# Per-batch tails in the last three phases of a fused graph layer and attention: placed by tables of their own, the last one in two halves of columns

### Which function is being tuned?

```python
x = x + gnn(layernorm(x), adj)             # relu(x W_upd + mean over neighbours + bias)
sx = einsum('bsh,ndh->bnsd', x, hl_w) + hl_b
q, k, v = ...                              # q: 4 experts for each of 4 heads
att = softmax(q k * d**0.5 + causal)
qkv = where(pad, 0, att @ v)
gs = softmax(qkv_of_all_experts . gate_w + gate_b)
mixed = sum over experts of qkv * gs
# from here on the kernel's "tail" of a batch
resid = sx[arange(nh), arange(nh)]
fx = layernorm(mixed + resid, ln_g, ln_b)
hx = where(fx == 0, 0, relu(where(fx == 0, 0, fx @ fc1.T + fc1_b))) 
hx = where(fx == 0, 0, hx @ fc2.T + fc2_b)
fout = layernorm(hx + fx, fn_g, fn_b)
fg = softmax(fout @ fgate_w.T)
out = x + fout * fg
```

### What was edited?

The last three phases get tables of their own. `NEAR` serves `v = 15`, which holds the tails of batches 12 (tail a) and 13 (tail b). `ENDING` serves `v = 16`, which holds the tail of batch 14 (tail b) beside the last heads; batch 15 is gated and mixed there in two parts, heads 0 to 2 and head 3. `FINAL` serves `v = 17`, which holds the tail of batch 15 alone, as tail c (row blocks 0 and 1, 256 columns) and tail d (row blocks 2 and 3). These two read `mixed` directly, and the store of batch 15 becomes two stores. The products of a tail run on GpSimd except in the final phase; before, they ran on VectorE in both of the last two phases. Tail b takes its tiles from buffers of the preparation that are idle by then, tails c and d from `PT`. The ring of mixed values has 2 places for 4. Iterations up to `v = 14` keep their tables (`STEADY`).

In the diff below several tables, the change of widths from `G16` to `t.groups`, and the split of the gating into `gate` and `weigh` by range of heads are cut.

```diff
-X2_RING, MIX_RING = 8, 4
+X2_RING, MIX_RING = 8, 2
...
+NEAR_VECTOR_AT = {
+    "stats": (0, 6), "upd0": (0, 6), "upd1": (1, 0), "agg0": (1, 0), "agg1": (1, 3), "x2": (1, 4), "stats2": (1, 9),
+    "nz": (3, 2), "gate": (2, 15), "gate2": (3, 3), "y": (0, 6), "xc": (0, 12), "var": (0, 14), "xs": (1, 0),
+    "nzf": (1, 10), "y2": (1, 15), "mean2": (2, 2), "xc2": (2, 3), "var2": (2, 10), "xs2": (2, 15), "head": (3, 8),
+    "head2": (3, 9), "out": (3, 15), "y_b": (0, 10), "xc_b": (0, 14), "var_b": (1, 1), "xs_b": (1, 5),
+    "nzf_b": (1, 11), "y2_b": (2, 5), "mean2_b": (2, 7), "xc2_b": (2, 8), "var2_b": (2, 15), "xs2_b": (3, 3),
+    "head_b": (3, 11), "head2_b": (3, 13), "out_b": (3, 15),
+}
...
+END_USES = [
+    ("mT", 0, 2, 0), ("nat0", 0, 4, 1), ("nat1", 0, 5, 0), ("L", 0, 7, 1), ("LT", 0, 15, 1), ("L", 1, 4, 0),
+    ("nat0", 1, 6, 1), ("nat1", 1, 7, 0), ("LT", 1, 9, 1), ("mT", 1, 10, 0), ("fxT_b", 1, 11, 0), ("h1T_b", 2, 0, 0),
+    ("mT", 2, 1, 0), ("h2_b", 2, 3, 1), ("L", 2, 5, 0), ("LT", 2, 6, 1), ("nat0", 2, 7, 0), ("nat1", 2, 9, 0),
+    ("nat0", 3, 0, 0), ("foT_b", 3, 0, 0), ("nat1", 3, 2, 1), ("L", 3, 3, 1), ("LT", 3, 5, 0), ("mT", 3, 9, 0),
+    ("fg_b", 3, 11, 0),
+]
+
+END_CHUNK_SLOT = [3, 3, 3, 5, 5, 6, 8, 8, 8, 10, 12]
+
+END_AV_SLOT = [10, 16, 19, 19]
+
+END_VECTOR_AT = {
+    "gate_a": (1, 12), "gate2_a": (2, 4), "gate_b": (3, 5), "gate2_b": (3, 5), "y_b": (0, 6), "xc_b": (0, 12),
+    "var_b": (0, 15), "xs_b": (1, 1), "nzf_b": (1, 15), "y2_b": (2, 5), "mean2_b": (2, 9), "xc2_b": (2, 10),
+    "var2_b": (2, 13), "xs2_b": (2, 15), "head_b": (3, 5), "head2_b": (3, 14), "out_b": (3, 14),
+}
+
+END_SCALAR_AT = {'lex_a': (2, 3), 'lex_b': (2, 13), 'sq_b': (0, 15), 'sq2_b': (2, 9), 'fex_b': (3, 12)}
+
+END_POOL_AT = {
...
+FIN_VECTOR_AT = {
+    "y": (0, 5), "xc": (0, 8), "var": (0, 10), "xs": (1, 0), "nzf": (1, 7), "y2": (2, 2), "mean2": (2, 2),
+    "xc2": (2, 2), "var2": (2, 12), "xs2": (2, 13), "head": (3, 7), "head2": (3, 11), "out": (3, 11), "y_b": (0, 8),
+    "xc_b": (0, 10), "var_b": (1, 4), "xs_b": (1, 4), "nzf_b": (1, 15), "y2_b": (2, 2), "mean2_b": (2, 8),
+    "xc2_b": (2, 8), "var2_b": (2, 14), "xs2_b": (3, 0), "head_b": (3, 14), "head2_b": (3, 14), "out_b": (3, 14),
+}
...
+LAST_PARTS = (range(0, 3), range(3, 4))
...
+STEADY = Order(USES, CHUNK_SLOT, AV_SLOT, ADD_SLOT, VECTOR_AT, SCALAR_AT, POOL_AT)
+NEAR = Order(NEAR_USES, CHUNK_SLOT, AV_SLOT, ADD_SLOT, NEAR_VECTOR_AT, NEAR_SCALAR_AT, NEAR_POOL_AT)
+ENDING = Order(END_USES, END_CHUNK_SLOT, END_AV_SLOT, END_ADD_SLOT, END_VECTOR_AT, END_SCALAR_AT, END_POOL_AT)
+FINAL = Order(FIN_USES, [], [], 0, FIN_VECTOR_AT, FIN_SCALAR_AT, FIN_POOL_AT)
...
-        self.tail = TAIL_LAG <= v < B + TAIL_LAG
+        self.tail = TAIL_LAG <= v < B
+        self.near = v == B - 1
         self.resid = v + 1 < NH
         self.ending = v >= B
-        self.pair = v == B + 1
-        self.uses = [(n, k) for n, k, _, _ in USES if self.has(n, k)]
+        self.last = v == B
+        self.final = v == B + 1
+        self.order = FINAL if self.final else ENDING if self.ending else NEAR if self.near else STEADY
...
-            return self.pair
+            return self.near or self.ending
...
-def tails(ph, v, a, b):
-
-    return ([(a, v - TAIL_LAG)] if ph.tail else []) + ([(b, v - TAIL_LAG + 1)] if ph.pair else [])
+def tails(ph, v, a, b, c, d):
+
+    if ph.final:
+        return [(c, v - 2), (d, v - 2)]
+    return ([(a, v - TAIL_LAG)] if ph.tail else []) + ([(b, v - 2)] if ph.near or ph.last else [])
...
-        squares = sb("squares", [P, 2, NH * C * (D + 1)])
-        tail_a = Tail(0, sem, lambda name, width: sb(name, [P, width])[:], squares[:, 0])
-        spare = PT[:].rearrange("p a w -> p (a w)")
-        taken = [0]
-
-        def from_spare(name, width):
-            taken[0] += width
-            return spare[:, taken[0] - width:taken[0]]
-
-        tail_b = Tail(B - 1, sem, from_spare, squares[:, 1])
+        squares = sb("squares", [P, 3, NH * C * (D + 1)])
+        free_early = [[adj_both[:].rearrange("p a w -> p (a w)"), 0]]
+        free_early += [[t[:].rearrange("p c f -> p (c f)"), 0] for t in (upd, agg, xin, xn)]
+        free_late = [[PT[:].rearrange("p a w -> p (a w)"), 0]]
+
+        def placed_in(free):
+            def tile(name, width):
+                at = next(f for f in free if f[1] + width <= f[0].shape[1])
+                at[1] += width
+                return at[0][:, at[1] - width:at[1]]
+            return tile
+
+        tail_a = Tail("a", 0, sem, lambda name, width: sb(name, [P, width])[:], squares[:, 0])
+        tail_b = Tail("b", B - 3, sem, placed_in(free_early), squares[:, 1], second=True)
+        tail_c = Tail("c", B - 1, sem, placed_in(free_late), squares[:, 2, 0:G16 // 2 * (D + 1)], c0=0, chunks=C // 2)
+        tail_d = Tail("d", B - 1, sem, placed_in(free_late), squares[:, 2, G16 // 2 * (D + 1):], second=True, c0=C // 2, chunks=C // 2)
+        all_tails = (tail_a, tail_b, tail_c, tail_d)
...
-                    if k == 3 and ph.prev:
+                    if k == 3 and ph.prev and not ph.ending:
...
+        def on_pool(ph, t):
+
+            return not ph.final
...
+                def mix_last(b, at):
+
+                    for part, heads in enumerate(LAST_PARTS):
+                        if at == ph.order.vector["gate_" + "ab"[part]]:
+                            if part == 0:
+                                dve.wait_ge(x_pool.sem, x_pool.after(b - 1, "mixed3"))
+                            gate(x_last, part, heads, 1 + part)
+                        if at == ph.order.vector["gate2_" + "ab"[part]]:
+                            weigh(x_last, part, heads, x_act.after(b + part, "lex"))
+                            for n in heads:
+                                mix_head(dve, b, n, x_last, part)
...
-                        for name in steps if ph.ending else ():
+                        for name in () if on_pool(ph, t) else steps:
...
+                        if ph.final:
+                            dve.wait_ge(x_pool.sem, x_pool.after(b, "mixed3"))
+                            values = mixed[:].rearrange("p c n d -> p (c n d)")
+                        else:
+                            dve.wait_ge(mix_kept, (b + 1) * 16)
+                            values = slot(mixring)
+                        step("y", nc.vector.tensor_tensor(t.y.rearrange("p g d -> p (g d)"), values[:, t.cols],
+                                                          resid[:].rearrange("p c n d -> p (c n d)")[:, t.cols], ALU.add))
                         mean("")
-                    if at == VECTOR_AT["xc"]:
...
```

More of the change, by code:

```diff
@@ new lines, with __init__ @@
+FIN_SCALAR_AT = {
+    "sq": (0, 12), "sq2": (2, 1), "fex": (3, 2), "sq_b": (1, 9), "sq2_b": (2, 10), "fex_b": (3, 5),
+}
+FIN_POOL_AT = {
+    "trs": (0, 1), "g": (0, 9), "fx": (2, 0), "h1m": (2, 4), "trs2": (2, 9), "g2": (2, 14), "fo": (2, 14),
+    "fmul": (3, 14), "trs_b": (0, 8), "g_b": (1, 0), "fx_b": (1, 2), "h1m_b": (1, 14), "trs2_b": (2, 12),
+    "g2_b": (3, 3), "fo_b": (3, 5), "fmul_b": (3, 14),
+}
+END_ADD_SLOT = 13
+LAST_PARTS = (range(0, 3), range(3, 4))
+class Order:
+    def __init__(self, uses, chunk, av, add, vector, scalar, pool):
+        self.uses, self.chunk, self.av, self.add = uses, chunk, av, add
+        self.vector, self.scalar, self.pool = vector, scalar, pool
+        self.bank = {(name, k): bank for name, k, _, bank in uses}
@@ L672, in tail @@
                 for step in ("g", "fx", "h1m", "g2", "fo", "fmul"):
-                    if at == POOL_AT[step] and not ph.ending:
+                    if at == ph.order.pool[t.use(step)] and on_pool(ph, t):
                         product(pool, ph, v, t, b, step)
@@ L740, in transposes @@
                 def transposes(dst, src, full):
-                    for c in range(C):
+                    for c in range(src.shape[1]):
                         mm = nc.tensor.transpose(dst[:, c * P:c * P + P], src[:, c, :], ident[:])
@@ L745, in side @@
                 def side(k, s):
-                    for name, uk, us, _ in USES:
+                    for name, uk, us, _ in ph.order.uses:
                         if (uk, us) != (k, s) or not ph.has(name, k):
@@ L866, in tail_use @@
                         dst, full = shared(t.use(name), k)
-                        for c in range(C):
+                        for c in range(t.chunks):
                             mm = nc.tensor.matmul(dst[:, c * P:c * P + P], t.h1m[:, c * P:c * P + P], fc2_s[:],
@@ L893, in body @@
                                     maxima(v, k, pos)
-                        for t, at in enumerate(AV_SLOT):
+                        for t, at in enumerate(ph.order.av):
                             lag = 2 + at // SLOTS
@@ L1006, in body @@
                         at = (k, s)
[L1007 removed]
+                        if ph.prep and at == ph.order.scalar["xn"]:
                             normalise(v + 1, xin, "")
[L1009 removed]
```

(49 more changed lines are left out.)

240 lines of the change are left out of this document (119 added, 121 removed), and 11 rows, old and new, of tables (NEAR_POOL_AT, NEAR_USES).

### Where does the old version spend its time?

The page is one execution under the profiler, slowest core; times in us unless marked ns, Lnnn a source line. Parts: engine busy times, 40 slices in busy tenths (PEclk is TensorE's granted clock), DMA queues, the critical chain, the costliest instruction groups (busy, mean ns, idle before and its releaser), DMA issues.

```text
span 1170.0 us, 33450 instructions
## 1 busy us (share of the span) xinstructions
PE 1053.2 (90%) x10397; PEld 646.9 (55%) x10464; DVE 907.8 (78%) x2525; ACT 649.3 (55%) x1458; POOL 612.3 (52%) x547
## 2 busy tenths in 40 slices
PE   6689999999999999999999999999999999989632
PEld 3345555565656556565656556565656565555312
DVE  3476676788888888888888888888888888877565
ACT  2236565565666575565666666665656666545310
POOL 3012251655557474756557474746557474738311
PEclk9689999999999999999999999999999999999855
DMA  3343334233243334243243334242342332320000
GB/s 116 85 119 81 113 84 120 70 90 108 79 124 86 105 84 123 62 114 89 79 124 88 103 86 121 68 123 75 79 125 87 104 88 75 85 80 21 5 18 18
DMA packets 81901, 102.45 MB, mean 88 GB/s; under 512 B 11700, under 2 KB 61364, under 8 KB 81844
## 3 DMA queue, kind: packets, MB, share of 16 engines
q1 hardware_dynamic: 81844, 101.72, 31.4%
HBM read 63.41 MB, written 23.07 MB: 74 GB/s over the span
## 4 chain that ended last, share of the span: by engine, by line
PE 59%; DVE 19%; issue 10%; ACT 5%; POOL 4%; DVEq 1%; DMA 1%; SPq 1%; ACTq 0%; POOLq 0%
PE O L735 10%; PE MX L703 7%; PE SH L797 7%; PE ST L720 7%; PE SH L825 5%; PE SH L778 3%; PE ST L723 3%; PE SH L770 3%; PE SH L814 3%; PE SH L742 2%; DVE bst L1085 2%; DVE masked L1075 2%; DVE qlo L1154 2%; PE SH L841 1%; PE SH L868 1%
## 5 line engine op out<-in xcount | busy, mean ns | idle before, releaser
L922 ACT ACTIVATE PT<-ST 128x512 f32<-128x512 f32 (+1 forms) x704 | 362.3, 559 | 99.9 <-PE ST L723 98.3
L1075 DVE CUSTOM_DVE_ANT_0 masked<-MX,maskrow 128x512 bf16<-128x512 f32 (+1 forms) x512 | 308.6, 620 | 62.1 <-PE MX L703 32.6
L571 POOL TENSOR_TENSOR psum<-PT 128x768 f32<-128x768 f32 x128 | 231.3, 1827 | 169.2 <-ACT PT L922 150.4
L703 PE MATMUL MX<-KT,QT 96*128 96x256 f16 (+3 forms) x1024 | 240.1, 304 | 19.0 <-DVE mx L1075 13.1
L720 PE MATMUL ST<-QT,KT 98*128 98x512 f16 (+1 forms) x704 | 234.4, 365 | 6.4 <-DMA QT<-mlo 1.5
L723 PE MATMUL ST<-masknegT,identb 128*128 128x128 bf16 x702 | 171.6, 244 | 0.0
L735 PE MATMUL O<-PT,V 128*32 128x512 f32 (+3 forms) x2048 | 167.5, 439 | 0.9 <-ACT PT L922 0.7
L1080 DVE TENSOR_REDUCE mx<-MX 128x2 f32<-128x512 f32 (+1 forms) x192 | 131.6, 685 | 38.4 <-PE MX L709 31.2
L703 PEld LDWEIGHTS MX<-KT,QT 96*128 96x128 f16 x1024 | 89.1, 99 | 119.3 <-DVE mx L1075 61.0
L638 POOL TENSOR_TENSOR trs<-tvs,mhalf 128x16 f32<-128x16 f32 x30 | 87.3, 2908 | 98.0 <-DVE tvs L1224 98.0
L720 PEld LDWEIGHTS ST<-QT,KT 98*128 98x128 f16 x704 | 69.5, 99 | 95.2 <-ACT PT L922 38.8
(11 more groups left out here) (186 smaller groups left out, 1757.1 us busy)
## 6 DMA issues: line engine op xcount, KB each, us to landing
QT<-q_scratch SPq DMA_DIRECT2D x128, 256.0 KB, 4.1
adj_i<-adj SPq DMA_DIRECT2D x16, 1024.0 KB, 7.7
q_scratch<-qhi SPq DMA_DIRECT2D x64, 128.0 KB
q_scratch<-qlo SPq DMA_DIRECT2D x64, 128.0 KB
mrep<-nonzero_scratch SPq DMA_DIRECT2D x64, 128.0 KB
xin<-x SPq DMA_DIRECT2D x16, 256.0 KB, 4.3
x2ring<-x SPq DMA_DIRECT2D x16, 256.0 KB, 4.3
KT<-khi SPq DMA_DIRECT2D x128, 32.0 KB, 3.2
```

What stands on the lines that cost most here:

```text
L571: pool.tensor_tensor(psum[:, e0:e0 + ne], first, second, ALU.add).then_inc(added, 1)
L703: mm = nc.tensor.matmul(MX[:, mx_bank(n, pos), i * w:i * w + w], QT[0:96, n, e0 + i, P * c:P * c + P], KT[0:96, n, 0:w], start=(i == 0), s ...
L922: nc.scalar.activation(PT[:, n % 2, a:a + ne * w], ST[:, (11 * n + c) % 2, 0:ne * w], ACT.Exp, scale=SCALE).then_inc(exp_done, 1)
L1075: nc.vector.tensor_tensor_reduce(out=masked[:, mx_bank(n, pos), 0:w], in0=MX[:, mx_bank(n, pos), 0:w], in1=maskrow[:, S - w:S], scale=1.0, ...
```

### What were the times without the change?

| what | value |
|---|---|
| median of 3 runs | 1170.78 us |
| profiled execution | 1171.85 us |
| its span in the trace | 1170.0 us |
| PE, DVE, ACT, POOL busy over the span | 90%, 78%, 55%, 52% |
| mean granted TensorE clock | 0.957 |
| chain that ended last | PE 59%, DVE 19%, issue 10%, ACT 5%, POOL 4% |

### What was expected?

TensorE was taken to carry the kernel as the last 160 us begin, then one chain through VectorE. Savings of 22 (final phase) and 8 (before it) less 4 (last maxima) gave 26 us, hence 1145 us, range 1135 to 1155.

### Faster or slower?

Run time stayed within half a per cent, up by 0.41%.

The changed kernel takes 1176.23 us (median of 5 runs, 1175.50 to 1176.32) against 1170.78 us before; the ratio is 1.0041 with an interval of 1.003 to 1.0052. The forecast was 1145 us. So it is slightly slower, where 26 us less were forecast. The profiled execution took 1175.97 us, its span is 1174.1 us.

A forecast was written before the change was run, and what follows sets the result against it.

The forecast's parts named there:

- the price of the phase to which a tail was moved: Phase of the last maxima: taking in a second tail fills VectorE, so the phase grows by some 4 us.
- the reading of the stretch before the last tail: Last masked output to last `y`: 21.3 us, about 13 expected with three of four heads gated and mixed earlier, 8 saved.
- the gain of the final phase: Final phase: one tail in two halves instead of two whole tails, 30 us for the former 52, 22 saved.
- this way of ending slower: Phase of the last maxima: queues upset, 14 us or more lost in each of two heads, about 1173 us; chance slower 0.03.
- the added 12 us: Phase of the last maxima: VectorE work the second tail adds, about 12 us, to 49.56 busy of 62.
- the end of the phase: Final phase: 30 us expected, from about 22 us of VectorE plus eight for stalls, TensorE trips and the store.

### Why was the prediction wrong?

The forecast was 26 us saved: 22 in the final phase and 8 ahead of it, less 4 given back in the phase of the last maxima. The kernel got 5.5 us slower. Two steps failed, the price of the phase to which a tail was moved and the reading of the stretch before the last tail; the gain of the final phase was right in kind and too large. Stretches are told below by the 64 masked outputs, the step by which VectorE masks the values of each head.

**The main cause: the phase of the last maxima had no room for a second tail.** The forecast gave it 4 us, from VectorE's 49.56 busy us of 62. From the 58th masked output (the first of that phase) to the 64th (the last of all) the kernel before takes 82.93 us, the changed one 103.16. The change put batch 13's tail there beside batch 12's. With it left out of the changed kernel that stretch takes 89.77 us and the kernel 1164.73 us, so this tail alone costs 13.4 us of the stretch and 11.5 us of the time. The forecast had named this way of ending slower, a second tail that upsets the in-order queues, but gave it a chance of 0.03 and a price of 14 us or more in each of two heads. What came, from this tail and the new orders together, was 9.9 us in one head and 7.4 in the three before it.

**Which engine.** With every step of that tail kept but fed with ready values, so that beyond the hand-over of the shared banks it waits for no step of its own on another engine, the kernel took 1172.9 us: its waits, those for GpSimd among them, are 3.3 of the 11.5 us. With its eight GpSimd steps (the forecast counted a dozen) taken away as well it took 1172.6 us, so their place in GpSimd's queue, busy as it is (19.06 of 22.35 us in the slowest head of the changed kernel), costs nothing that can be told from the scatter. With its VectorE steps and its store taken away and the GpSimd steps kept it took 1166.7 us, so some 6 us go with VectorE's steps. The last 2 us, down to 1164.7, belong to the tail's steps on the other engines together; they were not parted.

**Why an engine with idle time costs so much.** The forecast compared a mean, 80% busy, with the added 12 us. But VectorE also frees the banks in which TensorE puts the maxima and the shared products. From 1049 to 1068 us it was busy for 16.92 of 18.31 us, and TensorE only for 13.06; once it waited 1.99 us for a maxima bank behind five steps of the second tail. There lies the larger part of the 6 us: with the tail fed with ready values that head took 18.66 us, and with its VectorE steps taken away 14.19. In the next head, at 1072.74 us, VectorE scaled the second tail for 1.45 us with four maxima steps behind it, and TensorE was busy for 0.34 of 3.00 us; then its granted clock stood at 0.50, the lower of its levels (1.2 GHz of 2.4), from 1077 to 1080 us and at a mean of 0.61 over the next 3 us, while it worked all the time: a product of 0.66 us took 1.30, another of 1.07 us took 1.94. The Trainium skill says in "TensorE: Matmul & The Clock Gate", section "What's actually happening", that half rate is the default of the matmul clock and activity releases it; the fall after an idle stretch agrees. That head took 22.35 us for 12.42, and not by the second tail alone: without it the head still took 17.48 us, and with the old tables besides 15.14. The Trainium skill's "Perfetto Trace Analysis", section "Optimization Strategies", advises to look to the engines that keep the matmul engine waiting; here that was VectorE, though over the whole span TensorE led the busy shares (90% to 77%).

**The new tables of that phase cost some 3 to 5 us by themselves.** The forecast had no term for them. With the old ones in that phase, again without batch 13's tail, the kernel took 1160.11 us for 1164.73, and the six heads 86.66 us for 89.77; the 95% intervals of the two ratios touch. The traces point at one place: with the new tables TensorE waits 1.66 us for a shared bank that VectorE frees in batch 12's tail, behind maxima, before the product `nat_w,Om`; with the old tables that product goes to the other bank and the wait is not there. No run changed this bank alone.

**Another 3.7 us were lost ahead of the last masked output in the new order of the last heads.** Without the second tail and with the old tables in the phase of the last maxima, those six heads still took 86.66 us for 82.93, 2.7 of them in the head that ends with the first masked output of the next phase and 1.0 in the two behind it. The forecast had no term for this either, and what causes it stays open.

**The stretch before the last tail grew by 3.1 us where 8 saved were forecast.** The forecast read it as filled by a sum: gating of four heads, mixing of four and one tail's second half, of which three heads' share would go. In truth the second half of that other batch's tail runs through all but its first microseconds in both kernels, from the sum of its second product and its bias (`u`) to its output, and this chain of VectorE, GpSimd and TensorE steps sets the length: 19.2 us of the 25.0 in the changed kernel (1121.33 to 1140.51). In the kernel before, the mixing of four heads held this chain up by only 2.7 us (a product done at 1112.6 us was read at 1115.28), so little was to be won by moving it. In the changed kernel the gating and mixing of the last head hide in the chain, and its three products, now on GpSimd, take 1.26, 1.26 and 1.05 us for 0.69 each on VectorE. The three heads that were to be mixed early are mixed after the last masked output, so they delay the chain: `u` starts 5.8 us after it, and 1.4 us after it in the kernel before. With that mixing moved behind the tail's variance `u` started 2.4 us after it, yet the stretch only went from 24.99 to 24.10 us, as 5.2 us of mixing do not fit a power of 2.91.

**The final phase was right in kind.** 22 us saved were forecast, 18.3 were measured (51.92 to 33.59 us). The mis-sized term is the end of the phase: it was built from 22 us of VectorE and 8 us of stalls and store; VectorE was busy for 18.64 us, so 15 us went to the rest. The power over half the columns took 1.6 to 1.9 us and not 1.45, and VectorE stood idle for 1.6 to 1.8 us behind each of the four.

The sum of what was measured: -18.3 in the final phase, +3.1 before it, +20.2 in the heads up to the last masked output (13.4 the second tail, 3.1 the new tables of its phase, 3.7 the rest), -0.9 in a start that the change does not touch, which makes the +4.1 us between the spans.

### What carries over to other kernels?

When work is moved off an idle end into a busy phase, price it by the engine that frees the other engine's buffers there, stretch by stretch, not by its mean busy share: here 12 us into 20% of idle time cost 11.5 us of time. An engine that is nearly saturated can be a harmless place (GpSimd, busy for 20.8 of 21.4 us in a head with the tail fed with ready values; taking its steps away gained nothing) and one with free time a bad one. And before saying that a stretch will shrink, follow the chain that ends it: work that hides beside a chain gives nothing when it is taken away.

### What did the runs show of the hardware?

A short starvation of TensorE can cost twice: 0.34 us of work in 3 us was followed by 6 us of work at a granted clock of 0.50 to 0.61. In the kernel without the second tail the same head has one wait of 1.66 us in its place, and its mean granted clock stayed at 1.00.

VectorE can take three times as long beside GpSimd. In the changed kernel a sum of two tiles of 128x512 took 2.19 us beside a GpSimd addition, and 0.69 us alone. From 980 us on, in this trace and in that of the kernel before, every such step of more than 1 us lies beside a sum or product on GpSimd. Not every neighbour costs: beside that same pair of additions the masked output, one of whose inputs (`O`) lies in PSUM, took 0.69 us.

```profile
1087.27 4.48 POOL L687 TENSOR_TENSOR psum<-PT 128x768 f32<-128x768 f32 x2
...
1087.89 2.19 DVE L1447 TENSOR_TENSOR xn<-x2ring,adj_both 128x512 f32<-128x512 f32 x1
...
1090.12 0.69 DVE L1464 TENSOR_TENSOR Om<-O,mrep 128x512 f32<-128x512 f32 x1
...
1139.79 0.69 DVE L1447 TENSOR_TENSOR xn<-x2ring,adj_both 128x512 f32<-128x512 f32 x1 [1.22 <-POOL adj_both L716]
```

Nor does GpSimd's power, as the kernel before shows; the step beside it has two tiles in SBUF as inputs:

```profile
1126.49 2.90 POOL L638 TENSOR_TENSOR PT<-PT,mhalf 128x16 f32<-128x16 f32 x1
...
1127.45 0.69 DVE L581 TENSOR_TENSOR ty<-txs,wr_s 128x512 f32<-128x512 f32 x1
```

The Trainium skill's "GPSIMD Engine Reference", section "Specifications", states a contention with VectorE steps that have two inputs in SBUF, and the rows beside the additions agree; those beside the power do not show it. No run took the contention away, so its share in the 13.4 us is not known; in the scaling of 1.45 us, beside two GpSimd steps of the mixing, it is at most 0.8.
